# More matmuls without a use in three pauses of TensorE at the start of a gated attention kernel

## The edit

The warm-up ahead of the first rows has 24 matmuls of 128 columns in place of nine. A helper issues matmuls of 512 columns on constant data into a bank of the accumulators that is free there: four of them behind the second half's `attend0`, ahead of the wait for the LoRA sum and the joined heads, and one behind `project_v(0, 1, 2, 3)`, ahead of the wait for the second norm. Nothing waits for their results.

```diff
--- before.py
+++ after.py
@@ -45,7 +45,8 @@
 STRIPS = SEQ // STRIP
 ACT_HEADS = 3
 STREAM = 128
-WARMING = 9
+WARMING = 24
+FILLERS = 4
 PADDED = D - STRETCH + STREAM
 
 LORAS, RANK = 16, 32
@@ -819,6 +820,12 @@
             for n in range(WARMING):
                 pe.matmul(warm_ps[:, 0:P], averager[:], averager[:], start=True, stop=True)
 
+            def keep_busy(bank, count):
+
+                for _ in range(count):
+                    pe.matmul(bank[:], averager[:], band[:].rearrange("p (o k) -> p o k", o=1).broadcast_to([P, SLOTS, SPAN]),
+                              start=True, stop=True)
+
             def enter0(out_ps, n, rows, half, done):
                 pe.matmul(out_ps[:, 0:D // HALVES], w_diag[:, n], rows[:, half * D // HALVES:(half + 1) * D // HALVES],
                           start=True, stop=True).then_inc(done, 1)
@@ -952,11 +959,13 @@
             join0(0)
             pe.wait_ge(s["kraw"], 1)
             attend0(1, {0: lambda: project_v(0, 0)})
+            keep_busy(banks[6], FILLERS)
             pe.wait_ge(s["b_sum"], LORA_CHUNKS)
             pe.wait_ge(s["part"], QUAD * HALVES)
             pe.matmul(b_ps[0:RANK], eye_r[:], b_sum, start=True, stop=True).then_inc(s["b_eff"], 1)
             join0(1)
             project_v(0, 1, 2, 3)
+            keep_busy(banks[6], 1)
 
             pe.wait_ge(norms[1].applied, 1)
             turn_rows(t1_ps, s["t1"])
```

## The program it belongs to

```python
def _L0_xattn_ref(x, cond, Wq, bq, Wk, bk, Wv, bv, Wo, bo):
    q = _pointwise(Wq, bq, x)
    k = _pointwise(Wk, bk, cond)
    v = _pointwise(Wv, bv, cond)
    ...
    dots = jnp.einsum('bhdt,bhdtw->bhtw', qh, k_win) * scale
    attn = jax.nn.softmax(dots, axis=-1)
    out = jnp.einsum('bhtw,bhdtw->bhdt', attn, v_win)
    return _pointwise(Wo, bo, out.reshape(B, C, T))
...
x = x + jnp.tanh(g_xattn[0]) * _L0_xattn_ref(_layernorm(x, axis=-1), ctx_4096, ...)
x = x + jnp.tanh(g_ffn[0]) * _L0_ffn_ref(_layernorm(x, axis=-1), ...)
x = x + jnp.tanh(g_xattn[1]) * _L1_xattn_ref(_layernorm(x, axis=-1), ctx_4096, ctx_4096, ...)
x = x + jnp.tanh(g_ffn[1]) * _L1_ffn_ref(_layernorm(x, axis=-1), ...)
```

## Where the time went without the edit

| what | value |
|---|---|
| median of 3 runs | 151.19 us (150.71 to 151.41) |
| the profiled execution | 151.96 us; span of its slowest core, core 4, 150.2 us |
| cores 0, 3, 4 | spans 150.1, 150.0, 150.2 us; mean granted clock 0.911, 0.923, 0.924 |
| cores 1, 6 | spans 144.5, 145.3 us; mean granted clock 0.955, 0.955 |
| core 4, TensorE busy | 126.9 us (85%) |
| core 4, VectorE busy | 91.7 us (61%) |
| core 4, first projections start, first scores start | 8.44 us, 13.83 us |
| core 4, first attention's last TensorE product (`join0(1)`) | starts 43.02 us |

### Its profile

One profiled execution on the slowest core, in us unless ns is written; L12 is line 12 of the kernel. 1 busy time (PEld: TensorE's weight loads), 2 busy tenths in 40 slices (PEclk: granted clock), 3 DMA queues, 4 the chain that ended last, 5 costly groups with the idle time before them and its releaser, 6 DMA issues.

```text
span 150.2 us, 2269 instructions; the slowest of 8 cores (144.5 to 150.2 us)
## 1 busy us (share of the span) xinstructions
PE 126.9 (85%) x857; PEld 83.3 (55%) x857; DVE 91.7 (61%) x176; ACT 52.9 (35%) x97; POOL 56.7 (38%) x58
## 2 busy tenths in 40 slices
PE   7279989946496879699885989999999999999852
PEld 7265985622331666286664754748576674546730
DVE  0238499992528973466889979692855627504542
ACT  3049152553053200271725583352814132311210
POOL 5010005490008600189905599358495222010010
PEclk9955999996559999999999999999999999999975
DMA  4999999996960019999897800763910000000002
GB/s 94 204 294 309 320 338 330 345 326 194 352 221 4 0 44 393 297 292 312 343 275 284 279 7 0 271 288 100 419 46 0 0 0 0 0 2 0 0 4 70
DMA packets 5943, 26.49 MB, mean 176 GB/s; under 512 B 1483, under 2 KB 2379, under 8 KB 2988
## 3 DMA queue, kind: packets, MB, share of 16 engines
q1 hardware_dynamic: 5644, 25.84, 51.4%
q10 hardware_dynamic: 288, 0.50, 1.5%
HBM read 26.08 MB, written 0.26 MB: 175 GB/s over the span
## 4 chain that ended last, share of the span: by engine, by line
PE 52%; DVE 15%; issue 13%; POOL 12%; DMA 5%; ACT 1%; SPq 0%; DVEq 0%; POOLq 0%
PE products L1057 15%; PE products L899 11%; POOL wl L271 7%; DMA ctx_rows<-in_ctx 5%; PE products L1021 3%; POOL qx L545 3%; PE products L851 3%; PE products L1042 3%; PE products L823 2%; PE products L1065 2%; DVE kpad L626 2%; DVE S L609 2%; PE products L1007 2%; DVE smax L605 2%; DVE S L600 2%
## 5 line engine op out<-in xcount | busy, mean ns | idle before, releaser
L1057 PE MATMUL products<-ring,vT 128*128 128x512 f32 x56 | 26.2, 605 | 0.0
L271 POOL TENSOR_TENSOR wl<-ring,wh 128x1024 fp32r<-128x1024 f32 x7 | 20.2, 2885 | 0.0
L545 POOL TENSOR_TENSOR qx<-qx,tables 128x256 f32<-128x256 f32 x16 | 13.4, 858 | 11.2 <-ACT qx L435 11.1
L910 PE MATMUL products<-ring,ctxT 128*128 128x512 f32 x32 | 17.1, 654 | 0.0
L257 ACT ACTIVATE wh<-ring 128x1024 fp32r<-128x1024 f32 x16 | 16.4, 1052 | 0.8 <-DMA ring<-in_weights 0.8
L1057 PEld LDWEIGHTS products<-ring,vT 128*128 128x128 f32 x56 | 9.9, 189 | 11.4 <-issue 11.4
L137 POOL TENSOR_TENSOR norm_rstd<-norm_moments,norm_power 128x1 f32<-128x1 f32 x4 | 2.2, 555 | 37.0 <-DVE norm_moments L129 37.0
L550 POOL TENSOR_TENSOR S<-S,srec 128x256 f32<-128x256 f32 x8 | 7.4, 926 | 16.4 <-DVE srec L719 16.3
L271 DVE TENSOR_TENSOR wl<-ring,wh 128x1024 fp32r<-128x1024 f32 x9 | 13.3, 1495 | 0.0
L707 DVE TENSOR_TENSOR S<-products,cap 128x256 f32<-128x256 f32 x8 | 3.4, 423 | 15.3 <-PE products L1021 15.3
L899 PE MATMUL products<-wh,xTh 128*128 128x512 f32 x32 | 9.4, 415 | 0.7 <-ACT xTh L428 0.7
(11 more groups left out here) (135 smaller groups left out, 221.2 us busy)
## 6 DMA issues: line engine op xcount, KB each, us to landing
ring<-in_weights SPq DMA_DIRECT2D x23, 1024.0 KB, 9.9
small<-in_small ACTq DMA_DIRECT2D x1, 364.0 KB, 6.4
x<-in_x SPq DMA_DIRECT2D x1, 256.0 KB, 5.6
ctx_rows<-in_ctx SPq DMA_DIRECT2D x1, 256.0 KB, 7.1
ctxT<-in_ctxT SPq DMA_DIRECT2D x1, 256.0 KB, 12.0
tables<-in_tables SPq DMA_DIRECT2D x1, 256.0 KB, 15.6
PT<-in_router_A SPq DMA_DIRECT2D x1, 136.0 KB, 4.9
a_all<-in_A_shared SPq DMA_DIRECT2D x1, 128.0 KB, 17.0
```

What stands on the lines that cost most here:

```text
L271: eng.tensor_tensor(low[:, steps], piece(*use)[:, steps], high[:, steps].bitcast(F32), ALU.subtract)\
L545: pool.tensor_tensor(qsin[:, g % 2, :, here], qraw[:, g % 2, :, there], half_table(sinq, half), ALU.mult)\
L910: last = pe.matmul(bank[:], ctxT[:, k], w[:, k], start=(k == 0), stop=(k == KT - 1))
L1057: last = pe.matmul(out1_ps[:], left[:, h], w[:, h], start=(g == 0 and h == 0), stop=(g == GROUPS - 2 and h == GH - 1))
```

## Timing with the edit

Change in run time: +1.7%.

The kernel after takes 153.84 us (median of 6 runs, 152.73 to 154.22) against 150.95 us before (6 runs beside it): a ratio of 1.0169, 95% interval 1.0128 to 1.0211. The forecast was 148.4 us and a range of 145.4 to 150.9 us. The profiled execution after took 154.21 us, its slowest core 152.4 us. The first four experiments ran on another chip, where cores 0 to 3 had a lower clock than cores 4 to 7 in nearly every execution of every kernel, so I compare there the longest span among cores 4 to 7, as a mean over all executions.

What follows compares the result with a forecast made beforehand. Where the change acts, TensorE was taken as bound by its clock and by waits. The terms were -2 us (start), 0 us (fillers) and about -0.8 us (stall chance), giving 148.4 us, 80% range 145.4 to 150.9 us.

Steps and rivals of the forecast that it cites:

- The start: Ahead of the first projections: 24 warm-ups keep the clock up, scores start at 11.9 instead of 13.8 us; -2 us.
- The stop: 2.11 us issue stall before the dip near 36 us: two chances in five it moves off the chain, about -0.8 us.
- The premise: Only the slow cores seem to have the clock dip near 36 us: clock 0.92 against 0.955 on faster cores.
- a draw: Four fillers behind the second attention product: 1.4 to 1.8 us too long, about 1.4 us back from the clock; 0 us.
- The rival named for the slow side: Clock stays at 0.50 through the four fillers, 7.6 us in a 2.2 us pause: about 153.0 us; slower side 0.10.

Runs made afterwards that it cites:

- The first four experiments: 24 warm-ups without fillers 154.50 us; nine wide without fillers 152.19; nine wide with fillers 153.27; kernel before plus sixty idle instructions 154.58; kernel before 152.68 us.

## Afterwards

### Why the prediction was wrong

**The main cause** is the place of a stop of TensorE, which the longer instruction stream moved. In this program TensorE stops behind a fixed number of its instructions (the 344th matmul record in the kernels before and after, on all eight cores) until a packet with the next ones has come. Before, that fell 26 records into the second attention product (softmax times values, for the second half), with the last turn of the softmax and the first half's join already done. The 15 added warm-ups put the stop into that turn. There it is 2.6 to 4.0 us long in place of 1.0 to 2.9 us, more work is left behind it, and a second stop of up to 2.4 us follows on four cores. The same 3,072 warm-up columns issued as nine matmuls in place of 24, both without fillers, brought the longest span among cores 4 to 7 from 151.12 to 148.50 us: 2.6 us for the place alone (1.5 us on the mean of the four). Sixty instructions without any work, added to the kernel before, moved the stop in the same way and that span from 149.42 to 151.73 us (4 executions; a part of it is the time that these instructions held the first projections on some cores).

**The sum.** From those spans, with 149.42 us before: the start gives -0.9 us (nine wide matmuls, 148.50), the place of the stop +2.6 us, the fillers +1.0 us (149.51 with nine wide matmuls and the fillers). Together that is +2.7 us; measured, on another chip, +2.9 us (153.84 less 150.95). The kernel after was not run on the first of these chips, and the fillers were priced with the stop in its old place alone, so that the three terms simply add up is not shown.

**The start: right in mechanism, too large in size.** The prediction said that 24 warm-ups bridge the gap to the first rows, keep the clock up, and that about 2 us carry on. The warm-ups ended at 9.06 us on core 4, within the 8.1 to 9.1 us forecast; the clock at 9 to 11 us was 1.00 in place of 0.50, and the first attention product started at 25.93 in place of 27.71 us on core 4 and at 25.88 in place of 28.12 us on core 3. But at the end it was worth 0.9 us on the slowest of cores 4 to 7, and in the median time (152.19 against 152.68 us) no clear gain. The forecast took it from core 4, whose rows land at 8.44 us; before, four cores had theirs at 6.6 to 6.8 us, and with warm-ups that end no sooner than 8 us none can start that early. With nine wide matmuls the mean span of cores 4 to 7 did not move (147.5 before, 147.6 with them); only the slowest gained.

**The stop: the step that failed.** The prediction saw the 2.11 us stop, took it that only slow cores have a low clock behind it, and gave two chances in five that a longer program moves it off the chain, booked as -0.8 us (the low end: two fifths of its 2 to 4 us are 0.8 to 1.6 us). It moved, but stayed on the chain, and cost 2.6 us. The premise was wrong too: before, all eight cores had the stop and a clock of 0.50 at 37 to 39 us behind it, core 1 with its span of 144.5 us as well; a mean clock over a whole span doesn't say where a core was slow. The rows of a second core, and a count of the records ahead of the stop, show both.

**The fillers: "a draw" was a loss of 1.0 us.** The prediction had 3.6 to 4.0 us of fillers in a pause of 2.2 us, and 1.4 us given back by a clock that rises during them. On core 4 of the kernel after the sizes came out so: 3.70 us, and the product behind them 1.04 in place of 1.89 us; but the clock was back at 1.00 there when the fillers began (38 to 40 us). On core 3, the slowest, it was back too, and fell again within the fillers, right behind the second stop (stretch, length, busy times, clock, DMA):

```profile
38.00:40.00 2.00, 0.73 (x22) 0.44 (x8) 0.23 (x1) 0.00 (x0) 0.00 (x0) 1.00 0.52 147
40.00:43.00 3.00, 3.00 (x5) 1.28 (x4) 2.09 (x5) 0.00 (x0) 0.00 (x0) 0.53 1.00 317
```

The fillers took 5.40 us there. The two cores with a long second stop (1.26 and 2.39 us) lost the clock in this way, the two with a short one (0.30 and 0.47 us) kept it and their fillers took 3.70 us. So the moved stop seems to have made the fillers dear as well; no run tests that alone. With nine wide warm-ups, where the second attention product ends at the lower clock, they took 5.2 to 6.2 us on six of eight cores. The slowest core sets the time.

**The rival named for the slow side**, four fillers wholly at the lower clock for about 153.0 us, came near the measured 153.84 us for the wrong reason: without a filler, 24 narrow warm-ups already took 154.50 against 152.68 us before on the same chip. Its sum does not come out of its own terms either: 7.6 us in a pause of 2.2 us, less 2 us from the start, on 151.2 us, makes about 154.6 us.

**Why the instructions come late.** In every kernel here the trace holds seven DMA packets of 16,384 bytes in a queue of the kind "instruction", and at every one of these stops TensorE goes on 0.8 to 1.6 us behind the end of such a packet. With the weights in flight, the packet that ends the first stop begins to move 3.5 to 5.6 us after the first attention product has started. With two weight pieces held back, so that the DMA engines were at 0.26 and 0.08 in place of 1.04 and 0.97 in that stretch of core 4, it begins 0.9 to 2.3 us after, and at most 0.81 us of the first stop is left. So the instructions share the DMA engines with the weights, and wait behind them. That is not the whole of it: with nearly idle DMA engines (0.12 or less) one core still had a second stop of 1.29 us. What sets the rest of the delay stays open.

The Trainium skill, "Runtime: NRT & Kernel Launch", section "Instruction fetch mechanics", says that an engine's sequencer fetches its instructions in blocks of 256 (16 KiB) through its own DMA queue, and that the cost of crossing a block is mostly hidden. The packets of 16,384 bytes and the 127 records, each with a weight load, between the two stops agree with such blocks. That the cost is hidden agrees with the rest of the program, where TensorE shows no stop of this kind behind 46 us in any run. It does not hold for the first stop, which takes 0.9 to 4.0 us wherever the weights are in flight.

### What to carry to other kernels

Work without a use is not free even where its engine is idle: it also lengthens the instruction stream, and a stop for instructions that cost little can move to a place where everything waits behind it. Fill a pause with few wide operations rather than many narrow ones (nine matmuls in place of 24 for the same columns were worth 2.6 us here). When "issue" shows a stop of microseconds, count the instructions ahead of it on several cores, and look at what the DMA engines move in that stretch, the packets of the kind "instruction" among it. Size a filler for the clock that the pause has on the worst core.

### What the runs showed that I had not expected

Sixty instructions without any work, put ahead of the first projections at 5 us, moved a stop of 1.0 to 2.9 us to an earlier step of the program and made it 2.5 to 3.8 us long; the effect came some 25 us behind its cause. Holding back two weight pieces all but removed the first stop, and the time was handed to another engine at once: the copy behind ScalarE's wait of 5.96 us held TensorE for 4.7 us on one core. Whether a hold that ends sooner would keep the gain was not tried.
